# A graph kernel on one Trainium2 core: the second pass of the edges' ordering moved from the front stage into the edge stage

## Chip, cores and metric

One core of one Trainium2 chip. The time is device time in microseconds (us) of one execution of the program; lower is better.

## What is computed

Two graph layers over 50,000 nodes of width 128 and 50,000 edges (`src`, `dst`, sorted by `dst`). The first is attention over the edges with batch norms and an MLP, the second a convolution by degree. Cut to what matters here:

```python
h = relu(layernorm(x))
Q, K, V = h @ Wq, h @ Wk, h @ Wv;  E = edge_attr @ We          # 8 heads of 16
score = exp(clip((K[src] * Q[dst] / 4 * E).sum(-1), -5, 5))
wV, Z = segment_sum(V[src] * score, dst), segment_sum(score, dst)
y = batchnorm(h + wV / (Z + 1e-6))
x = x + batchnorm(y + relu(y @ W1 + b1) @ W2 + b2)
f = relu(layernorm(x))                                          # second layer
g = f * clip(out_degree, 1) ** -0.5
h_self  = segment_sum(g[src], dst);  h_inter = segment_sum(g[src] * f[dst], dst)
x = x + (h_self @ W_self + h_inter @ W_inter) * clip(in_degree, 1) ** -0.5 + f @ W_self
```

The second layer's sums walk the edges block by block of 256 destination nodes, so the program itself works out, on the chip, at which place of the ordered list each edge stands, and tables that say which tile of edges meets which block of nodes at which step.

## The kernel before

The program is a chain of stages, each with semaphores of its own and a barrier of all engines at its end (`Stage.__exit__`, L231 to L234): `prepare_stage` (the front), `edge_stages`, then five more over the nodes and the ordered edges. Edges stand in T = 391 tiles of 128 (the last of 80).

**Front (L320).** SP fills the table of the first layer's sums with zeros (L423, 26 transfers). The ordering has two passes. In the first, DVE makes a one-hot of the destination's block for each tile (`hot`, L526, 196 blocks, kept in `resident`) and PE counts them (L629); from the counts DVE makes `ends_row`, `base_high` and `base_low` (L531 to L552): where each block begins, tile by tile. In the second, per tile, PE puts three 196-column matmuls into `place_ps` (L652 to L654: both halves of the base, plus the count of the like edges ahead in the tile), DVE multiplies this by `hot` (L559, two tiles at a time) and ACT sums along the row into `place` (L464). Four PSUM banks are used in turn. Then DVE, with six matmuls and two transposes of PE, makes the step tables and `order_at` (L563 to L620). `order_at` is first read by `ordering` (L1580), in a later stage.

**Edge stage (L673).** 195 units of two tiles and one of a single tile, unrolled; each engine runs its own list of steps in order, in which `walk` (L120) gives each step a lag in units. POOL (L788) issues, per unit, four indirect gathers of node rows (L757: two tiles, two ends) and two indirect adds into the table (L763), each add only after the one before has landed (`rows_added`). DVE takes statistics of the gathered rows, ACT normalises them (L922), PE transposes and multiplies (L989 to L1006), DVE makes scores (L826 to L859) and messages (L871, L875), PE sums equal destinations (`group_up`, L1018), ACT copies these out (`group_sums`, L955), and POOL adds them. The lists before:

```python
walk(pool, EU, 2, [(0, gather_first), (4, add_first), (0, gather_second), (4, add_second)], ...)
walk(dve, EU, 2, [(4, score_and_compare), (2, stats), (2, one_hots), (4, messages), (2, mean_var)], ...)
walk(act, EU, 2, [(0, norm), (2, group_sums), (0, evacuate), (1, weights), (0, queries)], ...)
walk(pe, EU, 2, [(2, group_up), (1, turn_dst), (0, turn), (0, product), (0, count)], ...)
```

The waits that tie them: `gather_first` waits for ACT's `h` of two units before; `add_first` for `group_ready`; `messages` for the landing of the adds of two units before; `score_and_compare` for PE's transposes of `dst` and of the next unit's `attr`; `group_up` for `messages`. At the stage's end POOL waits until every add has landed (L790).

Of the kernel before, what the change touches and what calls it, by code (L numbers as in the profile page):

```python
# [25 lines left out]
FP16 = mybir.dt.float16  # L26
FP8 = mybir.dt.float8e4
# [5 lines left out]
P = 128  # L33
# [209 lines left out]
def build(nc, x, src, dst, edge_attr, Wq, Wk, We, Wv, bn1_g, bn1_b, W1, b1, W2, b2, bn2_g, bn2_b,  # L243
          W_self, W_inter, out):
    ctx = ExitStack()
    with ctx:
# [36 lines left out]
        with ExitStack() as merge:  # L283
# [10 lines left out]
            with ExitStack() as edges:  # L294
# [13 lines left out]
                k["ends_row"] = eb("ends_row", [P, B])  # L308

# [7 lines left out]
        output_stage(nc, k, out)  # L317


def prepare_stage(nc, k, src, dst, Wq, Wk, We, Wv, bn1_g, bn1_b, W1, b1, W2, b2, bn2_g, bn2_b, W_self, W_inter):  # L320
# [3 lines left out]
    with ctx:  # L324
# [3 lines left out]
        def sem(name):  # L328
# [10 lines left out]
        count_i = sb("count_i", [P, SPAN], I32)  # L339
        block_i = sb("block_i", [P, 2], I32)  # L340
        ends_i = sb("ends_i", [P, T], I32)
        ones = k["ones"]
        ones_h = sb("ones_h", [P, P], FP16)
        after_h = sb("after_h", [P, P], FP16)
        after_8 = sb("after_8", [P, P], FP8)
        ident_h = sb("ident_h", [P, P], FP16)
        band_h = sb("band_h", [P, 2 * P - 1], FP16)
        band = sb("band", [P, 2 * P - 1], FP8)
        hot = k["resident"].bitcast(FP8)[:, :, :].rearrange("p a n -> p (a n)")[:, 0:T * B]\
            .rearrange("p (t b) -> p t b", t=T)  # L350
# [6 lines left out]
        base_high = sb("base_high", [P, 4, B], FP16)  # L357
        base_low = sb("base_low", [P, 4, B], FP16)
        chosen = sb("chosen", [P, 4, 2, B])
        chosen_too = sb("chosen_too", [P, 4, B], FP16)  # L360
        place = sb("place", [P, T])
        place_i = sb("place_i", [P, T], I32)
        place_low = sb("place_low", [P, T], I32)
        ends_col = sb("ends_col", [P, 2])
        final_i = sb("final_i", [P, 2], I32)
        final_col = sb("final_col", [P, 2])
        row_i = sb("row_i", [P, B], I32)
        passed = sb("passed", [P, 2, SPAN], FP16)
        block_row = sb("block_row", [P, SPAN])
        step_block = sb("step_block", [P, SPAN], I32)  # L370
        step_tile = sb("step_tile", [P, SPAN], I32)
# [12 lines left out]
        base_ready, placed, chosen_ready, place_ready = (  # L384
            sem("base_ready"), sem("placed"), sem("chosen_ready"), sem("place_ready"))
        ends_ready, ends_turned, passed_ready, passed_counted = (
            sem("ends_ready"), sem("ends_turned"), sem("passed_ready"), sem("passed_counted"))
        until_ready, until_counted = sem("until_ready"), sem("until_counted")
# [5 lines left out]
        place_ps = [bank[c][:, 0:2 * B].rearrange("p (j b) -> p j b", j=2) for c in range(4)]  # L394
        ends_ps = bank[4]
        passed_ps = [bank[5][:, 0:SPAN // 2], bank[6][:, 0:SPAN // 2]]
        until_ps = bank[7][:, 0:T]
        PAIRS = (T + 1) // 2
# [13 lines left out]
        with nc.Block() as block:  # L412
# [36 lines left out]
            @block.scalar  # L449
            def _(act):  # L450
                for to, of in weight_loads:
                    act.dma_start(to, of).then_inc(weights_loaded, 16)

                for c in range(4):
                    act.wait_ge(counted, c + 1)
                    act.activation(tally[:, c, :], count_ps[c], ACT.Copy).then_inc(tally_ready, 1)

                for t in range(T):
                    q, j = t // 2, t % 2
                    if j == 0:  # L460
                        act.wait_ge(chosen_ready, q + 1)
                    if t >= 4:
                        act.wait_ge(place_ready, t - 3)
                    act.activation(chosen_too[:, t % 4, :], chosen[:, q % 4, j, :], ACT.Copy,  # L464
                                   accum_out=place[:, t:t + 1]).then_inc(place_ready, 1)
                act.wait_ge(weights_loaded, 16 * len(weight_loads))

            @block.vector
            def _(dve):
# [7 lines left out]
                dve.memset(ends_col[:, :], 1e9)  # L477
# [61 lines left out]
                dve.tensor_copy(k["ends_row"][:, :], ends_row).then_inc(ends_ready, 1)  # L539
# [12 lines left out]
                dve.tensor_copy(base_low[:, :, :], piece_i[:, :, :]).then_inc(base_ready, 1)  # L552

                for q in range(PAIRS):
                    w = min(2, T - 2 * q)
                    dve.wait_ge(placed, q + 1)
                    if q >= 4:
                        dve.wait_ge(place_ready, 2 * (q - 3))
# [3 lines left out]
                dve.wait_ge(ends_turned, 1)  # L562
                dve.tensor_copy(ends_col[:, 0:1], ends_ps[:, 0:1])  # L563
                dve.tensor_copy(ends_col[0:B - P, 1:2], ends_ps[0:B - P, P:P + 1]).then_inc(chain, 1)
                dve.wait_ge(chain, next(n))
                dve.tensor_scalar(final_i[:, :], ends_col[:, :], float(P - 1), None, ALU.add).then_inc(chain, 1)
                dve.wait_ge(chain, next(n))
                dve.tensor_scalar(final_i[:, :], final_i[:, :], 7, None, ALU.logical_shift_right)\
                    .then_inc(chain, 1)
                dve.wait_ge(chain, next(n))  # L570
# [1338 lines left out]
```

## Time and profile before

| what | value |
|---|---|
| median of 3 runs | 3846.99 us (3846.95 to 3847.21) |
| the profiled execution | 3845.38 us, its span 3843.6 us |
| busy share of the span | POOL 65%, DVE 67%, PE 67%, ACT 49% |
| mean granted clock of TensorE | 0.784 |
| second pass and tables in the front | 107.47 to 256.02 us |
| edge stage | 256.9 to about 2051 us |

The median lies 1.6 us above the profiled execution. Shares of the whole span are averages over seven stages with different limits, so the argument reads each stage by its own windows. Most matmuls of the edge stage are in float32.

### The profile page before, as it was taken

To read this page: it belongs to the slowest core of one execution; us is meant where nothing else is said; L and a number is where in the kernel's file an instruction comes from. 1 tells how busy PE (TensorE), PEld (TensorE's weight loads), DVE (VectorE), ACT (ScalarE), POOL (GpSimd) and SP (SyncE) were. 2 spreads that over 40 slices of the span, in tenths; PEclk is the share of its full clock that TensorE was granted. 3 is DMA by queue.
4 is the path that set the end of the run, shared out by engine and by line. 5 is a ranking of instruction groups with operands and counts; after the bars stand their busy time and mean duration, and the time that the engine had idled before them with its cause. 6 is when DMAs were issued, how large, how long until landed. Compare 5 with 4: busy or idle time off the path is not lost. (4 is left out here: it accounts for less than half of the span.)

```text
span 3843.6 us, 63288 instructions
## 1 busy us (share of the span) xinstructions
PE 2559.5 (67%) x12933; PEld 1893.9 (49%) x12933; DVE 2566.0 (67%) x9742; ACT 1881.2 (49%) x5510; POOL 2499.2 (65%) x2263
## 2 busy tenths in 40 slices
PE   4866666666666666666662335999433577887898
PEld 3644455454545544555451222444222456677888
DVE  9775555555555555555556997666788444556998
ACT  0863333333333333333335886444699312346887
POOL 0027777777777777777775776777571477775343
PEclk9987776767787777777775556999655589999999
DMA  7003333333333333333334574034479423344576
GB/s 312 2 22 61 61 61 60 61 61 60 61 61 60 61 60 61 62 60 61 60 57 141 175 257 150 4 114 152 152 251 374 138 73 95 117 136 137 163 250 224
DMA packets 288195, 435.05 MB, mean 113 GB/s; under 512 B 58830, under 2 KB 135790, under 8 KB 284594
## 3 DMA queue, kind: packets, MB, share of 16 engines
q1 hardware_dynamic: 165232, 299.69, 23.2%
q0 software_dynamic: 106336, 106.13, 15.8%
q10 hardware_dynamic: 16354, 26.27, 1.9%
q8 instruction: 90, 1.47, 0.2%
q14 instruction: 183, 1.50, 0.1%
HBM read 253.23 MB, written 178.64 MB: 112 GB/s over the span
## 5 line engine op out<-in xcount | busy, mean ns | idle before, releaser
L757 POOL DMA_INDIRECT rows_in<-in_x_dram,ends x782 | 767.3, 981 | 494.9 <-POOLq L233 253.4
L763 POOL DMA_INDIRECT table<-group,target x391 | 630.2, 1612 | 145.0 <-issue 126.3
L922 ACT ACTIVATE h<-rows_in,negmean 128x128 f32<-128x128 f32 (+1 forms) x782 | 249.8, 390 | 500.9 <-DVE negmean L810 500.9
L1713 PE MATMUL bank<-e_g,e_hot 128*128 x2344 | 395.5, 319 | 124.6 <-DVE e_hot L1674 111.6
L1584 POOL DMA_INDIRECT order<-pair,order_at x391 | 374.5, 958 | 156.8 <-issue 131.3
L1654 POOL DMA_INDIRECT e_g<-g,e_order x391 | 375.1, 959 | 121.9 <-issue 105.4
L1002 PE MATMUL bank<-Wkv,hT 128*128 128x256 f32 (+1 forms) x782 | 358.8, 553 | 142.4 <-ACT hT L949 142.4
L1018 PE MATMUL bank<-message,same 128*128 128x144 f32 (+1 forms) x782 | 181.9, 365 | 402.6 <-DVE message L875 402.6
L1713 PEld LDWEIGHTS bank<-e_g,e_hot 128*128 128x128 f32 x2344 | 335.3, 209 | 185.1 <-issue 166.2
L1674 DVE TENSOR_SCALAR e_hot<-e_wide,e_key,block_base 128x256 f32<-128x256 f32 x586 | 262.7, 449 | 240.9 <-PE bank L1713 102.4
L799 DVE BATCH_NORM_STATS2 stat<-rows_in 128x6 f32<-128x128 f32 (+1 forms) x782 | 170.6, 281 | 376.0 <-DMA rows_in<-in_x_dram,ends 376.0
L1018 PEld LDWEIGHTS bank<-message,same 128*128 128x128 f32 (+1 forms) x782 | 130.5, 227 | 503.2 <-DVE message L875 503.2
L914 ACT ACTIVATE q<-bank 128x256 f32<-128x256 f32 x196 | 75.0, 382 | 423.3 <-PE bank L1006 423.3
L1002 PEld LDWEIGHTS bank<-Wkv,hT 128*128 128x128 f32 (+1 forms) x782 | 165.0, 262 | 211.6 <-ACT hT L949 211.6
L1232 PE MATMUL bank<-ident,b_h 128*128 128x128 f32 x392 | 108.8, 433 | 224.8 <-POOL b_h L1138 224.8
L1783 POOL TENSOR_TENSOR f_total<-f_hs,f_h 128x512 f32<-128x512 f32 x98 | 124.5, 1270 | 201.4 <-DVE f_hs L1827 201.4
L1691 ACT ACTIVATE e_acc<-bank 128x256 f32<-128x256 f32 x196 | 75.0, 383 | 349.5 <-PE bank L1713 346.9
L989 PE MATMUL bank<-ident,h 128*128 128x128 f32 (+1 forms) x782 | 186.4, 383 | 82.4 <-ACT h L922 81.9
L826 DVE TENSOR_TENSOR same<-bank,dst_f 128x256 f32<-128x256 f32 x196 | 83.0, 424 | 233.0 <-PE bank L982 231.4
L1004 PEld LDWEIGHTS bank<-Wq,hT 128*128 128x128 f32 (+1 forms) x782 | 211.4, 270 | 47.7
L1573 PE MATMUL bank<-ident,d_zn 128*128 128x128 f32 x392 | 108.9, 434 | 177.9 <-ACT d_zn L1486 177.7
L1004 PE MATMUL bank<-Wq,hT 128*128 128x128 f32 (+1 forms) x782 | 203.8, 354 | 0.0
(228 smaller groups left out, 7186.9 us busy)
## 6 DMA issues: line engine op xcount, KB each, us to landing
table<-a_zeros SPq DMA_DIRECT2D x26, 1084.5 KB
b_acc<-table SPq DMA_DIRECT2D x97, 288.0 KB
attr<-in_edge_attr_dram SPq DMA_DIRECT2D x195, 128.0 KB
b_xg<-in_x_dram SPq DMA_DIRECT2D x97, 256.0 KB
d_xg<-in_x_dram SPq DMA_DIRECT2D x97, 256.0 KB
g<-d_g SPq DMA_DIRECT2D x97, 256.0 KB, 3.9
sums<-e_acc ACTq DMA_DIRECT2D x97, 256.0 KB
f_total<-sums SPq DMA_DIRECT2D x97, 256.0 KB
```

What stands on the lines that cost most here:

```text
L757: pool.indirect_dma_start(rows_in[0:s.rows, s.slot, j, end, :], None, x, bass.IndirectOffsetOnAxis(ends[0:s.rows, 2 * s.index + j, end:end ...
L763: pool.indirect_dma_start(table, bass.IndirectOffsetOnAxis(target[0:s.rows, 2 * s.index + j:2 * s.index + j + 1], 0), group[0:s.rows, s.sl ...
L799: last = dve.bn_stats(stat[0:s.rows, s.slot, a, :], rows_in[0:s.rows, s.slot, a // 2, a % 2, :])
L922: last = act.activation(h[0:r, s.slot, a, :], rows_in[0:r, s.slot, a // 2, a % 2, :], ACT.Relu, bias=negmean[0:r, s.slot, a:a + 1])
L989: last = pe.transpose(rowsT[:, a, 0:r], h[0:r, s.slot, a, :], ident[0:r, 0:r])
L1002: pe.matmul(kv[s.slot][0:r, j, :, :].rearrange("p a f -> p (a f)"), hT[:, s.slot, 2 * j, 0:r], k["Wkv"][:, :], start=True, stop=True)
L1004: pe.matmul(qe[s.slot][0:r, j, 0, :], hT[:, s.slot, 2 * j + 1, 0:r], k["Wq"][:, :], start=True, stop=True)
L1018: last = pe.matmul(grp[0:r, j, :], same[0:r, s.slot, j, 0:r], message[0:r, s.slot, j, :], start=True, stop=True)
L1584: pool.indirect_dma_start(k["order"], bass.IndirectOffsetOnAxis(k["order_at"][0:r, t:t + 1], 0), k["pair"][0:r, t, :], None).then_inc(stor ...
L1654: pool.indirect_dma_start(g[0:r, t % GR, :], None, k["g"], bass.IndirectOffsetOnAxis(order[0:r, t, 0:1], 0)).then_inc(landed[t % GR], 16)
L1674: dve.tensor_scalar(hot[:, i % HR, :], wide[:, :], key[:, bass.ds(tile, 1)], k["block_base"][:, i:i + 1], ALU.subtract, ALU.is_equal)\
L1713: last = pe.matmul(spans[:, bass.ds(bank + 4 * c, 4), :].rearrange("p a n -> p (a n)"), hot[:, i % HR, c * P:(c + 1) * P], rows, start=Fal ...
```

## The change

The first pass stays in the front, which now ends with `base_low`. The second pass is put into the edge stage, two tiles per unit: on PE `put_first` between the transposes and the products and `put_second` after the count, on DVE `choose_first` ahead of the messages and `choose_second` ahead of the scores, on ACT `places` at the end of a unit. `place_ps` is now one 196-column strip for one tile, in the same PSUM bank as the group sums (`bank_group`), in place of four banks of two tiles each. For that `group_up` waits also for `choose_second`, and `put_first` for `group_sums`. The step tables and `order_at` follow at the end of the edge stage. DVE multiplies one tile at a time (391 instructions of 196 elements in place of 196, all but one of 392); PE's and ACT's instructions are the same in number and shape. No DMA and no POOL instruction is added or moved within its stage.

In `prepare_stage`, out of the blocks of ACT and DVE (PE's block loses L644 to L670 alike):

```diff
-                for t in range(T):
-                    q, j = t // 2, t % 2
...
-                    act.activation(chosen_too[:, t % 4, :], chosen[:, q % 4, j, :], ACT.Copy,
-                                   accum_out=place[:, t:t + 1]).then_inc(place_ready, 1)
...
-                dve.tensor_copy(base_low[:, :, :], piece_i[:, :, :]).then_inc(base_ready, 1)
-
-                for q in range(PAIRS):
...
-                    dve.tensor_tensor(chosen[:, q % 4, 0:w, :], place_ps[q % 4][:, 0:w, :],
-                                      hot[:, 2 * q:2 * q + w, :], ALU.mult).then_inc(chosen_ready, 1)
...
+                dve.tensor_copy(base_low[:, :, :], piece_i[:, :, :])
```

In `edge_stages`, the strip in PSUM, and then DVE, ACT and PE:

```diff
+        place_ps = bank_group[:, 2 * ROW:2 * ROW + B]
...
+                def choose(t):
+                    dve.wait_ge(placed, t + 1)
+                    if t >= 4:
+                        dve.wait_ge(place_ready, t - 3)
+                    dve.tensor_tensor(chosen[:, t % 4, :], place_ps, hot[:, t, :], ALU.mult)\
+                        .then_inc(chosen_ready, 1)
...
-                walk(dve, EU, 2, [(4, score_and_compare), (2, stats), (2, one_hots), (4, messages),
-                                  (2, mean_var)], EDGE_SIZES, unrolled=True)
+                walk(dve, EU, 2, [(4, choose_second), (4, score_and_compare), (2, stats), (2, one_hots),
+                                  (3, choose_first), (4, messages), (2, mean_var)], EDGE_SIZES, unrolled=True)
 
                 dve.wait_ge(counted, EU + 1)
                 dve.tensor_copy(k["out_deg"][:, :], hist_ps)
+
+                dve.wait_ge(ends_turned, 1)
+                dve.tensor_copy(ends_col[:, 0:1], ends_ps[:, 0:1])
...
+                def places(s):
+                    for t in range(2 * s.index, 2 * s.index + s.tiles):
+                        act.wait_ge(chosen_ready, t + 1)
+                        if t >= 4:
+                            act.wait_ge(place_ready, t - 3)
+                        act.activation(chosen_too[:, t % 4, :], chosen[:, t % 4, :], ACT.Copy,
+                                       accum_out=place[:, t:t + 1]).then_inc(place_ready, 1)
...
                     pe.wait_ge(message_ready, s.done)
+                    pe.wait_ge(chosen_ready, min(2 * s.index + 4, T))
...
+                def put(t):
+                    c, tt = t // P, t % P
+                    if t:
+                        pe.wait_ge(chosen_ready, t)
+                    only = ident_h[:, tt:tt + 1].broadcast_to([P, P])
+                    pe.matmul(place_ps, only, base_high[:, c, :], start=True, stop=False)
+                    pe.matmul(place_ps, only, base_low[:, c, :], start=False, stop=False)
+                    pe.matmul(place_ps, after_8[:, :], hot[:, t, :], start=False, stop=True).then_inc(placed, 1)
+
+                def put_first(s):
+                    if s.had(2):
+                        pe.wait_ge(group_ready, s.index - 1)
+                    put(2 * s.index)
...
-                walk(pe, EU, 2, [(2, group_up), (1, turn_dst), (0, turn), (0, product), (0, count)],
+                walk(pe, EU, 2, [(2, group_up), (1, turn_dst), (0, turn), (0, put_first), (0, product), (0, count),
+                                 (0, put_second)],
                      EDGE_SIZES, unrolled=True)
+                pe.wait_ge(message_ready, EU + 1)
+                pe.transpose(ends_ps[:, 0:P], k["ends_row"][:, 0:P], ident[:, :])
...
```

TensorE (PE), one unit of the edge stage before, from the group sums (`message,same`) over the transposes of `dst_f`, `attr` and `h` and the products to the count (`hot_hi,hot_lo`):

```order
L1018 MATMUL bank<-message,same 128x144 x2
L971 MATMUL bank<-ident,dst_f 128x128 x2
L982 MATMUL bank<-ident,attr 128x128 x2
L989 MATMUL bank<-ident,h 128x128 x4
L1002 MATMUL bank<-Wkv,hT 128x256
```

The same place in the changed kernel, with its own line numbers:

```order
L1007 MATMUL bank<-message,same 128x144 x2
L959 MATMUL bank<-ident,dst_f 128x128 x2
L970 MATMUL bank<-ident,attr 128x128 x2
L977 MATMUL bank<-ident,h 128x128 x4
L1026 MATMUL bank<-base_high,ident_h 128x196
L1027 MATMUL bank<-base_low,ident_h 128x196
L1028 MATMUL bank<-resident,after 128x196
L990 MATMUL bank<-Wkv,hT 128x256
```

Three matmuls of `put_first` now stand between the transposes of `h` and the first product. The end of the unit in the changed kernel, from the count to the next unit's group sums:

```order
L1016 MATMUL bank<-hot_hi,hot_lo 128x392 x2
L1026 MATMUL bank<-base_high,ident_h 128x196
L1027 MATMUL bank<-base_low,ident_h 128x196
L1028 MATMUL bank<-resident,after 128x196
L1007 MATMUL bank<-message,same 128x144 x2
```

Three more, of `put_second`, now stand where the next group sums followed the count directly. VectorE (DVE), from the second tile's one-hots over the messages and the statistics to the first step of the scores, before:

```order
L892 TENSOR_SCALAR hot_lo<-count_h,src_lo 128x128
L894 TENSOR_SCALAR hot_hi<-count_h,src_hi 128x392
L871 TENSOR_TENSOR wr<-message,rstd 128x16
L875 TENSOR_TENSOR message<-bank,wr 128x128 x2
L807 BN_AGGR mv<-stat 128x2 x4
L810 TENSOR_SCALAR negmean<-mv 128x4
L826 TENSOR_TENSOR same<-bank,dst_f 128x256
```

And in the changed kernel:

```order
L796 TENSOR_SCALAR hot_lo<-count_h,src_lo 128x128
L798 TENSOR_SCALAR hot_hi<-count_h,src_hi 128x392
L806 TENSOR_TENSOR chosen<-bank,resident 128x196
L775 TENSOR_TENSOR wr<-message,rstd 128x16
L779 TENSOR_TENSOR message<-bank,wr 128x128 x2
L711 BN_AGGR mv<-stat 128x2 x4
L714 TENSOR_SCALAR negmean<-mv 128x4
L806 TENSOR_TENSOR chosen<-bank,resident 128x196
L730 TENSOR_TENSOR same<-bank,dst_f 128x256
```

One multiplication (`choose_first`) stands ahead of the messages, the other (`choose_second`) between the statistics and the scores.

## Rows read from the trace of the kernel before

**Rows 1.** Timeline, both ends of the second pass (start us, us, instruction)

```profile
106.90 0.57 DVE L552 CAST a_base_low<-a_piece_i 128x784 f16<-128x784 int32 x1
...
255.46 0.56 DVE L619 SCALAR_TENSOR_TENSOR order_at<-a_place_low,a_place_i 128x391 int32<-128x391 int32 x1
...
256.90 3.13 SPq L748 DMA_DIRECT2D attr<-in_edge_attr_dram  x3
```

**Rows 2.** Window of 2 us: end of the zero fill (last: DMA share, GB/s)

```profile
76.00:78.00 2.00, 0.86 (x8) 0.63 (x8) 2.00 (x2) 0.00 (x0) 0.00 (x0) 1.00 0.05 22
```

**Rows 3.** Waits of POOL, 280 to 2000 us (total us, times, longest us)

```profile
POOL rows_in L757 <- issue: 231.8, 761, 0.3
POOL rows_in L757 <- ACT h L922: 1.6, 1, 1.6
```

**Rows 4.** Lines of POOL, 280 to 2000 us (busy, mean | idle)

```profile
L757 POOL DMA_INDIRECT rows_in<-in_x_dram,ends x762 | 748.2, 982 | 233.4 <-issue 231.8 <-ACT h L922 1.6
L763 POOL DMA_INDIRECT table<-group,target x380 | 613.1, 1613 | 125.4 <-issue 125.4
```

**Rows 5.** Window of 800 us: busy PE, PEld, DVE, ACT, POOL, clock, DMA, GB/s

```profile
1000.00:1800.00 800.00, 520.32 (x2302) 399.07 (x2302) 467.90 (x2562) 300.75 (x970) 632.97 (x531) 0.75 0.33 61
```

**Rows 6.** Lines, 107 to 257 us: DVE, one tile multiplied

```profile
L559 DVE TENSOR_TENSOR a_chosen<-bank,resident 128x196 f32<-128x196 f32 x1 | 0.4, 363 | 0.1
```

**Rows 7.** Lines of DVE, 280 to 2000 us

```profile
L799 DVE BATCH_NORM_STATS2 stat<-rows_in 128x6 f32<-128x128 f32 x764 | 166.6, 281 | 363.0 <-DMA rows_in<-in_x_dram,ends 363.0
L892 DVE TENSOR_SCALAR hot_lo<-count_h,src_lo 128x128 f16<-128x128 f16 x382 | 123.8, 324 | 0.0
L894 DVE TENSOR_SCALAR hot_hi<-count_h,src_hi 128x392 f16<-128x392 f16 x382 | 133.1, 349 | 0.0
L826 DVE TENSOR_TENSOR same<-bank,dst_f 128x256 f32<-128x256 f32 x191 | 81.1, 424 | 225.0 <-PE bank L982 225.0
L871 DVE TENSOR_TENSOR wr<-message,rstd 128x16 f32<-128x16 f32 x191 | 33.3, 174 | 97.3 <-DMA table<-group,target 96.6
```

**Rows 8.** Timeline of one unit: DVE, PE, ACT, POOL

```profile
1005.49 0.17 DVE L810 TENSOR_SCALAR negmean<-mv 128x4 f32<-128x4 f32 x1
...
1005.22 0.76 PE L1018 MATMUL bank<-message,same 128*128 128x144 f32 x4 [0.62 <-DVE message L875]
...
1005.69 1.28 ACT L922 ACTIVATE h<-rows_in,negmean 128x128 f32<-128x128 f32 x4 [1.32 <-DVE negmean L810]
1007.30 0.39 ACT L955 ACTIVATE group<-bank 128x288 f32<-128x288 f32 x1
...
1011.83 0.98 POOL L757 DMA_INDIRECT rows_in<-in_x_dram,ends  x1 [0.30 <-issue]
...
1014.39 1.61 POOL L763 DMA_INDIRECT table<-group,target  x1 [0.30 <-issue]
```

**Rows 9.** Timeline, POOL: a gather as the edge stage starts, adds at its end

```profile
261.67 0.94 POOL L757 DMA_INDIRECT rows_in<-in_x_dram,ends  x1 [0.30 <-issue]
...
2035.96 1.55 POOL L763 DMA_INDIRECT table<-group,target  x1 [2.14 <-DMA table<-group,target]
2040.15 1.45 POOL L763 DMA_INDIRECT table<-group,target  x1 [2.64 <-DMA table<-group,target]
```

**Rows 10.** Timeline of PE at the lower clock, two half units

```profile
1036.78 1.22 PE L1002 MATMUL bank<-Wkv,hT 128*128 128x256 f32 x2 [0.69 <-ACT hT L949]
...
1041.84 1.33 PE L1018 MATMUL bank<-message,same 128*128 128x144 f32 x4 [0.63 <-DVE message L875]
...
1045.57 0.70 PE L1002 MATMUL bank<-Wkv,hT 128*128 128x256 f32 x2 [0.69 <-ACT hT L949]
```

**Rows 11.** Timeline, DVE and SP: first table step, edge stage end, next stage

```profile
244.18 0.15 DVE L563 COPY a_ends_col<-bank 128x1 f32<-128x1 f32 x1
...
2031.99 0.55 DVE L904 COPY out_deg<-bank 128x392 f32<-128x392 f32 x1
...
2051.23 0.33 SPq L1106 DMA_DIRECT2D b_xg<-in_x_dram  x1
```

More of the change, by code:

```diff
@@ L393, in prepare_stage @@
         total_ps = bank[0][:, 0:B]
[L394 to L398, printed above, removed]
         weight_loads = [
@@ L562, in _ @@
[L562 to L569, printed above, removed]
@@ L570, in _ @@
-                dve.wait_ge(chain, next(n))
-                dve.tensor_scalar(final_col[:, :], final_i[:, :], 1.0, None, ALU.max).then_inc(chain, 1)
-                dve.wait_ge(chain, next(n))
-                dve.tensor_tensor(final_col[:, :], final_col[:, :], block_i[:, :], ALU.add).then_inc(chain, 1)
-                dve.wait_ge(chain, next(n))
-                for c in range(2):
-                    last = dve.tensor_scalar(passed[:, c, :], count_i[:, :], final_col[:, c:c + 1], None, ALU.is_ge)
@@ new lines, in _ @@
+                dve.tensor_scalar(final_i[:, :], final_i[:, :], 7, None, ALU.logical_shift_right)\
+                    .then_inc(chain, 1)
+                dve.wait_ge(chain, next(n))
+                dve.tensor_scalar(final_col[:, :], final_i[:, :], 1.0, None, ALU.max).then_inc(chain, 1)
+                dve.wait_ge(chain, next(n))
+                dve.tensor_tensor(final_col[:, :], final_col[:, :], block_i[:, :], ALU.add).then_inc(chain, 1)
+                dve.wait_ge(chain, next(n))
+                for c in range(2):
+                    last = dve.tensor_scalar(passed[:, c, :], count_i[:, :], final_col[:, c:c + 1], None, ALU.is_ge)
@@ new lines, in _ @@
+                last.then_inc(passed_ready, 1)
+                dve.wait_ge(passed_counted, 1)
+                for c in range(2):
+                    last = dve.tensor_copy(block_row[:, c * (SPAN // 2):(c + 1) * (SPAN // 2)], passed_ps[c])
+                last.then_inc(chain, 1)
+                for c in range(2):
+                    last = dve.tensor_scalar(passed[:, c, 0:T], ends_i[:, :], ends_col[:, c:c + 1], None, ALU.is_ge)
+                last.then_inc(until_ready, 1)
+                dve.wait_ge(chain, next(n))
@@ new lines, in _ @@
+                dve.tensor_scalar(k["block_base"][:, :], block_row[:, :], -float(WIDE), None, ALU.mult)
+                dve.tensor_copy(step_block[:, :], block_row[:, :])
+                dve.tensor_tensor(step_tile[:, :], count_i[:, :], block_row[:, :], ALU.subtract).then_inc(chain, 1)
+                dve.wait_ge(chain, next(n))
+                dve.scalar_tensor_tensor(k["steps"][:, 0, :], step_block[:, :], float(TILES), step_tile[:, :],
+                                         ALU.mult, ALU.add).then_inc(chain, 1)
@@ new lines, in _ @@
+                dve.wait_ge(chain, next(n))
+                dve.tensor_scalar(step_tile[:, :], step_tile[:, :], GR - 1, None, ALU.bitwise_and)
+                dve.tensor_scalar(step_block[:, :], step_block[:, :], BR - 1, None, ALU.bitwise_and)\
+                    .then_inc(chain, 1)
+                dve.wait_ge(chain, next(n))
+                dve.scalar_tensor_tensor(k["steps"][:, 1, :], step_block[:, :], float(GR), step_tile[:, :],
+                                         ALU.mult, ALU.add)
@@ L906, in _ @@
+                dve.wait_ge(chain, next(n))
+                dve.tensor_scalar(place_i[:, :], place_i[:, :], 7, None, ALU.logical_shift_right).then_inc(chain, 1)
+                dve.wait_ge(chain, next(n))
+                dve.scalar_tensor_tensor(k["order_at"][:, :], place_low[:, :], float(T), place_i[:, :],
+                                         ALU.mult, ALU.add).then_inc(chain, 1)
             @block.scalar
```

187 lines of the change are left out of this document (80 added, 107 removed).

## The prediction

> **What bounds the kernel now.** I read by stage, the front first, then the edge stage, the only two stages that the change touches.
>
> In the front, the last result of the first pass (`base_low`) is there at 106.90 + 0.57 = 107.47 us, the last of the tables (`order_at`) at 255.46 + 0.56 = 256.02, and the next stage's first transfer follows at 256.90 [rows 1]. So the second pass and the tables stand 148.55 us on the path alone. Nothing else holds the front that long: in the window 76 to 78 us the zero fill of the table is down to a DMA share of 0.05 and 22 GB/s [rows 2].
>
> In the edge stage, from 280 to 2000 us, POOL waited for another engine once, 1.6 us, and all its other idle time is issue, at most 0.3 us before a gather [rows 3]. Its gathers were busy 748.2 us and idle 233.4 before, its adds 613.1 and 125.4 [rows 4]: together 1720.1 us of a window of 1720. So POOL is the bound, and a unit of four gathers (762 / 4 = 190.5 units) takes 9.03 us. The others have room: from 1000 to 1800 us PE was busy 520 us, DVE 468, ACT 301 of 800, at a mean granted clock of 0.75 [rows 5], that is about half the time at 1.2 and half at 2.4 GHz.
>
> **The change part by part.** It leaves POOL's list as it is and puts DVE's, ACT's and PE's pass beside it.
>
> *Removed from the front:* 148.55 us, the whole stretch, because DVE ends the front in either form [rows 1]. I expect the same 0.9 us of barrier behind it.
>
> *Multiplications on DVE.* 391 of one tile, 363 ns each [rows 6], 0.73 us per unit. DVE idles per unit 363.0 / 191 = 1.90 us for the gathered rows, 1.18 for PE's transposes (`same`, L826) and 0.51 for the landed adds (`wr`, L871) [rows 7]. `choose_first` falls into the 0.51, `choose_second` into the 1.18, each shorter than its gap. So nothing of it is on the path: 0. Were the cover gone, 0.73 us x 196 = 143 us would come in.
>
> *Sums on ACT.* Two per unit at its end, where ACT waits for the next statistics; ACT is busy 301 of 800 us [rows 5]. 0.
>
> *The new wait of `group_up`.* In the unit shown it began at 1005.22, on the messages; now it also needs `choose_second`, which stands behind the mean and variance: 1005.49 + 0.17 + 0.36 = 1006.02, so 0.8 us later [rows 8]. Behind it on PE stand the transposes of `dst` and `attr`, for which DVE's scores wait, and then those of `h`. DVE takes the 0.8 out of the 1.90 that it waits for the gathers. Does POOL feel it? The group sums were copied by 1007.30 + 0.39 = 1007.69, and the add that needs them starts at 1014.39: 6.7 us of room. `h` was ready at 1005.69 + 1.28 = 1006.97, and the gather that reuses its rows starts at 1011.83: 4.9 us [rows 8]. So 0.
>
> *Matmuls on PE.* Six per unit. In the front the whole pass took (244.18 - 107.47) / 391 = 0.35 us per tile, with everything [rows 1, 11], so `put_first` and `put_second` cost PE at most 0.35 each at the higher clock, twice that at the lower. `put_first` falls where PE waits 0.69 us for `hT` [rows 10]. 0 while PE has room; the price without it is in the first rival.
>
> *POOL beside a busier DVE.* This the trace does not show directly. A gather took 0.94 us while DVE had nothing to do at the stage's start and an add 1.55 at its end [rows 9], against means of 982 and 1613 ns [rows 4]: 42 ns x 782 + 63 ns x 391 = 57 us that POOL now pays beside a DVE busy 58% [rows 5], 5.3 us per unit. The multiplications add 0.73, 14% more: at most 8 us, if each microsecond of DVE costs the same. The lower end is 0. I take 2, nearer to nothing, because what is seen to collide is the one-hot compares: 128 elements take 324 ns where 392 take 349 in the same operation [rows 7].
> The Trainium skill (SBUF — State Buffer, § Who interferes with whom) has it that a VectorE instruction with at most one SBUF input, outside the two-port modes, does not contend with GpSimd. The multiplication reads PSUM and one SBUF tile, so by that rule this term is 0 and the time 2 us less. The same section says that copies and tensor-scalar operations in a two-port mode block GpSimd fully; no run here shows it for the tables, which would meet POOL's last adds.
>
> *The tables at the stage's end.* DVE's last step before was over at 2031.99 + 0.55 = 2032.54; the chain of tables took 256.02 - 244.18 = 11.84 us in the front [rows 1, 11]. With 1 us for PE's two transposes ahead it ends near 2045.4, and with the 0.9 of the barrier the next stage could start at 2046.3. It started at 2051.23 [rows 11], because POOL's last adds are issued at 2035.96 and 2040.15 [rows 9] and must land. So the tables are covered by 4.9 us: 0. Below nothing it can't be; above, 0 to 1 us if table steps hold up an add.
>
> *Filling the stage.* The first units have no slack from POOL's queue yet; 0 to 2 us, I take 0.
>
> **Sum.** 3845.38 - 148.55 + 2 = 3698.8 for the profiled execution, which stands 1.6 us under the median; so **3700.5 us**.
>
> **Rivals.**
>
> *PE's chain becomes the bound.* At the lower clock a unit's PE work went from 1036.78 to 1041.84 - 0.63 = 1041.21, product to count, 4.43 us, and from 1041.84 to 1045.57, group sums to product, 3.73 [rows 10]: 8.16. Now 0.70 of `put_second` and 0.36 of `choose_second`, on which the next group sums wait, plus some 0.1 for the semaphores, come in between: 9.3 against POOL's 9.03. Were the clock low throughout, 0.3 us x 196 = 57 us would come back: 3757. For it: the wait is a closed turn, PE to DVE to PE, twice per unit. Against: the mean clock is 0.75 [rows 5], and POOL's 4.9 us of room take up some 16 low units in a row. It decides from 9.03 us of PE turn on. Chance 0.07.
>
> *DVE's new work holds POOL.* If each multiplication keeps POOL from working for its whole length, 391 x 0.363 = 142 us come back, and the tables, holding the last adds in the same way, 11.8: 153.8 against 148.55 saved, **3852**, slower than before. It decides from (148.55 - 11.84) / 391 = 0.35 us per multiplication. For it: POOL's instructions are longer beside DVE than alone [rows 4, 9]. Against: 5.3 us of DVE per unit now cost POOL only 57 / 196 = 0.29, a twentieth of their length. Chance 0.05.
>
> *The tables aren't hidden.* The change then moves less than it says: if what delays the next stage to 2051.23 comes after DVE too, the 11.84 + 1 us of tables stand on the path again: 3713. For it: the trace does not say what fills the time after the last add. Against: the front's barrier took 0.9 us [rows 1]. Chance 0.06.
>
> **How the numbers follow.** The forecast has 0.82, the rivals 0.07, 0.05 and 0.06. A measurement of this kernel can tell about 0.2%, 8 us, from no change. Faster by more: the forecast, the first and the third rival, 0.95; slower by more: most of the second, 0.04; within: 0.01, where it holds POOL not quite so long. The range: below, 2 us for the collision term and some 6 for one-hots that now meet fewer gathers, 3692; above, 6 more of the collision term, 1 and 2 of end and start, and the tables at 12.8, 3722. It leaves out most of the first rival and all of the second, about 0.1.
>
> **What would show it.** Right: the edge stage starts near 108 us; POOL's waits there are again issue alone, its unit 9.03 us, gathers 980 to 990 ns; the idle time of `wr` and `same` on DVE shrinks by about 0.36 each per unit or moves into the gathers' wait; the next stage starts some 148 us earlier. Wrong: POOL waits for ACT's `h` or for group sums (first rival); gathers or adds clearly longer (second); DVE's `order_at` after the last add has landed (third).

## The result, and the profile after

The changed kernel takes **3697.26 us** (3693.57 to 3701.33, 4 runs) against 3846.97 (3845.83 to 3847.21, 4 runs): ratio 0.961, 95% interval 0.960 to 0.963, 149.7 us faster. Forecast was 3700.5, between 3692 and 3722. The profiled execution of the changed kernel took 3701.33 us (span 3698.5), the longest of the four; against that of before the span is 145.1 us shorter. In the lines, PE is TensorE (PEld its weight loads), DVE VectorE, ACT ScalarE, POOL GpSimd and SP SyncE.

The timeline of the changed kernel, both ends of the edge stage (start us, us, instruction):

```profile
106.92 0.57 DVE L527 CAST base_low<-a_piece_i 128x784 f16<-128x784 int32 x1
108.26 0.82 SPq L652 DMA_DIRECT2D attr<-in_edge_attr_dram  x2
109.08 1.13 POOL L661 DMA_INDIRECT rows_in<-in_x_dram,ends  x1 [104.80 <-POOLq L233]
...
1896.97 1.62 POOL L667 DMA_INDIRECT table<-group,target  x1 [2.64 <-DMA table<-group,target]
...
1902.29 0.56 DVE L883 SCALAR_TENSOR_TENSOR order_at<-place_low,place_i 128x391 int32<-128x391 int32 x1
1908.24 0.33 SPq L1128 DMA_DIRECT2D b_xg<-in_x_dram  x1
```

The front's last result is `base_low`, as before, but now the edge stage's first transfer follows it at once: 108.26 us in place of 256.90 [rows 1], 148.64 earlier. At the other end the last add of POOL is issued at 1896.97, the tables end at 1902.29 + 0.56 = 1902.85, and the next stage starts at 1908.24.

What POOL waited for, 130 to 1852 us (total us, times, longest us), against [rows 3]:

```profile
POOL rows_in L661 <- issue: 231.6, 760, 0.3
POOL table L667 <- issue: 124.3, 374, 1.2
POOL table L667 <- DMA table<-group,target: 4.1, 5, 1.1
POOL rows_in L661 <- ACT h L902: 1.9, 1, 1.9
```

Issue is still nearly all. New against that execution of before are 4.1 us, in five adds, that waited for the add ahead of them to land.

Lines of POOL, DVE and PE in the same stretch (busy us, mean ns | idle before), against [rows 4, 7]:

```profile
L661 POOL DMA_INDIRECT rows_in<-in_x_dram,ends x761 | 746.9, 981 | 233.5 <-issue 231.6 <-ACT h L902 1.9
L667 POOL DMA_INDIRECT table<-group,target x380 | 613.6, 1615 | 128.8 <-issue 124.3 <-DMA table<-group,target 4.1 <-DVE target L756 0.3
...
L703 DVE BATCH_NORM_STATS2 stat<-rows_in 128x6 f32<-128x128 f32 x760 | 165.7, 280 | 211.8 <-DMA rows_in<-in_x_dram,ends 211.0
L806 DVE TENSOR_TENSOR chosen<-bank,resident 128x196 f32<-128x196 f32 x382 | 134.5, 352 | 0.0
L798 DVE TENSOR_SCALAR hot_hi<-count_h,src_hi 128x392 f16<-128x392 f16 x381 | 131.3, 345 | 0.0
L796 DVE TENSOR_SCALAR hot_lo<-count_h,src_lo 128x128 f16<-128x128 f16 x380 | 119.3, 314 | 0.0
L730 DVE TENSOR_TENSOR same<-bank,dst_f 128x256 f32<-128x256 f32 x191 | 80.9, 424 | 335.2 <-PE bank L970 324.3 <-PE bank L959 10.9
L775 DVE TENSOR_TENSOR wr<-message,rstd 128x16 f32<-128x16 f32 x191 | 33.0, 173 | 37.5 <-DMA table<-group,target 36.9
...
L1007 PE MATMUL bank<-message,same 128*128 128x144 f32 x764 | 178.1, 368 | 236.5 <-DVE message L779 234.1 <-issue 1.4 <-DVE chosen L806 1.1
L1026 PE MATMUL bank<-base_high,ident_h 128*128 128x196 f16 x382 | 110.7, 290 | 312.1 <-DVE chosen L806 306.0
```

Gathers and adds last what they lasted: 981 and 1615 ns against 982 and 1613. A POOL unit is 1722 / (761 / 4) = 9.05 us (9.03). DVE's 382 multiplications take 134.5 us and none starts after idle time. DVE's idle time moved: before `stats` (L703) 211.8 us where it was 363.0, before `wr` (L775) 37.5 where it was 97.3, but before `same` (L730) 335.2 where it was 225.0. On PE the second placing (L1026) waits 306 us for the first one's multiplication, and `group_up` (L1007) waits 236.5. The profile puts 234.1 of these down to the messages (L779), but those had long been done. One unit on DVE and PE:

```profile
1002.22 0.49 DVE L779 TENSOR_TENSOR message<-bank,wr 128x128 f32<-128x128 f32 x2
...
1003.11 0.36 DVE L806 TENSOR_TENSOR chosen<-bank,resident 128x196 f32<-128x196 f32 x1
1003.57 0.73 PE L1007 MATMUL bank<-message,same 128*128 128x144 f32 x4 [1.30 <-DVE message L779]
...
1004.35 0.38 PE L970 MATMUL bank<-ident,attr 128*128 128x128 f32 x2
1004.83 0.42 DVE L730 TENSOR_TENSOR same<-bank,dst_f 128x256 f32<-128x256 f32 x1 [1.36 <-PE bank L970]
```

The messages end at 1002.71, `choose_second` ends at 1003.47, and `group_up` starts at 1003.57. In all units from 130 to 1850 us it starts 0.09 to 0.15 us behind `choose_second` and at least 0.85 behind the messages; in the kernel before, it started 0.05 behind the messages. So the multiplication releases it in every unit, and the transposes behind it on PE, for which `same` waits, come that much later.

The window of 800 us that answers to [rows 5] (busy PE, PEld, DVE, ACT, POOL, then granted clock):

```profile
850.00:1650.00 800.00, 507.47 (x2821) 396.37 (x2822) 510.94 (x2729) 367.55 (x1326) 630.89 (x530) 0.86 0.34 61
```

DVE went up from 468 to 511 us, ACT from 301 to 368, and PE, with six more matmuls per unit, went *down* from 520 to 507, as its granted clock is 0.86 of 2.4 GHz instead of 0.75.

Where the 145.1 us came from: the front is 148.6 shorter, the edge stage 5.7 longer (108.26 to 1908.24 = 1800.0, before 256.90 to 2051.23 = 1794.3), all that follows 2.1 shorter.

### The profile page after: what moved, and what is told of

Read it like the earlier page. It is cut to its first block and busy times, and to the rows that moved or that the text cites. A ratio compares the mean times of both kernels' runs of the same rounds, so it can differ in the third digit from the quotient of the medians.

```text
span 3698.5 us, 64066 instructions
## 1 busy us (share of the span) xinstructions
PE 2412.5 (65%) x12933; PEld 1805.2 (49%) x12933; DVE 2563.4 (69%) x9937; ACT 1891.1 (51%) x5510; POOL 2501.3 (68%) x2263
## 5 line engine op out<-in xcount | busy, mean ns | idle before, releaser
L1007 PE MATMUL bank<-message,same 128*128 128x144 f32 (+1 forms) x782 | 182.9, 368 | 252.1 <-DVE message L779 249.7
L990 PE MATMUL bank<-Wkv,hT 128*128 128x256 f32 (+1 forms) x782 | 293.1, 461 | 74.8 <-ACT hT L929 74.8
L703 DVE BATCH_NORM_STATS2 stat<-rows_in 128x6 f32<-128x128 f32 (+1 forms) x782 | 170.5, 280 | 223.4 <-DMA rows_in<-in_x_dram,ends 222.6
L730 DVE TENSOR_TENSOR same<-bank,dst_f 128x256 f32<-128x256 f32 x196 | 82.9, 423 | 342.1 <-PE bank L970 329.6
L1026 PE MATMUL bank<-base_high,ident_h 128*128 128x196 f16 x391 | 113.3, 290 | 315.5 <-DVE chosen L806 309.3
L1007 PEld LDWEIGHTS bank<-message,same 128*128 128x128 f32 (+1 forms) x782 | 136.3, 236 | 293.5 <-DVE message L779 293.5
L1026 PEld LDWEIGHTS bank<-base_high,ident_h 128*128 128x128 f16 x391 | 42.8, 109 | 412.0 <-DVE chosen L806 384.3
L990 PEld LDWEIGHTS bank<-Wkv,hT 128*128 128x128 f32 (+1 forms) x782 | 137.3, 220 | 133.6 <-ACT hT L929 133.6
L1254 PEld LDWEIGHTS bank<-ident,b_h 128*128 128x128 f32 x392 | 70.0, 217 | 258.2 <-POOL b_h L1160 183.4
L1395 PE MATMUL bank<-c_y,W 128*128 128x512 f32 x392 | 186.4, 599 | 8.4 <-ACT c_y L1342 8.4
```

What stands on the lines that cost most here:

```text
L703: last = dve.bn_stats(stat[0:s.rows, s.slot, a, :], rows_in[0:s.rows, s.slot, a // 2, a % 2, :])
L990: pe.matmul(kv[s.slot][0:r, j, :, :].rearrange("p a f -> p (a f)"), hT[:, s.slot, 2 * j, 0:r], k["Wkv"][:, :], start=True, stop=True)
L1007: last = pe.matmul(grp[0:r, j, :], same[0:r, s.slot, j, 0:r], message[0:r, s.slot, j, :], start=True, stop=True)
L1254: last = pe.transpose(banks[s.bank][:, j * r:(j + 1) * r], h1[0:r, s.slot, j, :], k["ident"][0:r, 0:r])
L1395: last = pe.matmul(up[s.bank][c][:, 0:w], k["W1"][:, c * D:(c + 1) * D], y[:, s.slot, 0:w], start=True, stop=True)
```

## The experiments

The theory: POOL's list of gathers and adds alone sets the edge stage, so the pass is free beside it, and the tables are free behind it. Rivals: the multiplications hold POOL; PE's turn of waits is close to binding; the small growth of the stage is the pass's doing.

### The same kernel again

No edit.

> The changed kernel as it is, once more, for its spread and for a second profile. Theory (the pass is covered by POOL): 0.961 of the time before, 3693 to 3702 us, and in the edge stage POOL waits for issue alone but for a few late landings of adds. The first four times lay in two groups, 3693.6 and 3694.4 against 3700.1 and 3701.3; the first profile is one of the longer ones and shows 4 us in which POOL waited for an add to land between the units, which the profile before does not. If these late landings make the spread, a profile of a shorter execution shows none or few of them. If the extra 4 us come from slower gathers or adds beside a busier DVE, every profile shows them and the means stand above 982 and 1613 ns.

Measured: 3696.43 us (3693.89 to 3698.0). Its profile, of a 3696.43 us run, has nine late landings of adds, 5.9 us, more than the first profile's five in a longer run. So, by these two profiles, late landings are not what makes one run of this kernel longer than another. Gathers and adds are not clearly slower than before either, with means of 979 and 1615 ns.

### The tables back in the front

```diff
+                dve.tensor_copy(ends_col[:, 0:1], ends_ps[:, 0:1])
...
+                dve.tensor_copy(k["finals"][:, 0:B], row_i[:, :])
```

These lines, and PE's part of them, move from `edge_stages` into `prepare_stage` behind `base_low`; `order_at` stays at the end of the edge stage.

> The step tables go back to the front's end, behind base_low; the second pass and order_at stay in the edge stage. Theory (the tables are hidden at the stage's end behind POOL's last adds and its 6.9 us drain): the front ends some 10 us later (the chain took 254.28 - 244.18 = 10.1 us) and nothing comes back at the other end, so 3697 + 10 = 3707 us, 3703 to 3711. Rival (the tables stand on the path at the stage's end as well): it only moves them, 3697 us.

Measured: 3708.94 us (3706.97 to 3710.3), 12.5 more than the changed kernel. Timeline of this kernel, the first table step and the edge stage's first transfer and gather:

```profile
107.00 0.15 DVE L545 COPY a_ends_col<-bank 128x1 f32<-128x1 f32 x1
...
118.47 0.81 SPq L720 DMA_DIRECT2D attr<-in_edge_attr_dram  x2
119.29 1.13 POOL L729 DMA_INDIRECT rows_in<-in_x_dram,ends  x1 [115.02 <-POOLq L233]
```

The edge stage starts 10.2 us later than in the changed kernel (118.47 against 108.26) and lasts as long without the tables, 1799.8 us to the next stage's first transfer, as with them, 1800.0 and 1798.8 in the two profiles. So at the end of the edge stage the tables are free. The other 2 us of the 12.5 are within the spread of runs of one kernel. What covers them there is seen in the changed kernel, in the instructions of the line that closes the edge stage's block (count, ns, start):

```profile
L644 POOLq DRAIN  x1: 6922/6922/6922, 1900.4 to 1900.4; - x1
```

After its last add POOL's queue shows a drain of 6.9 us, to 1907.3, and the next stage starts 0.9 us later. DVE is done at 1902.85, so the cover is 1908.24 - 0.9 - 1902.85 = 4.5 us (forecast 4.9). The drain starts at 1900.4, after POOL's wait for the last add to land, so the landing itself was over 2.4 us before DVE was done and alone would not have covered the tables.

### Every multiplication twice

```diff
+                    dve.tensor_tensor(again[:, t % 4, :], place_ps, hot[:, t, :], ALU.mult)
                     dve.tensor_tensor(chosen[:, t % 4, :], place_ps, hot[:, t, :], ALU.mult)\
```

> Each of DVE's 391 multiplications is done twice, the first time into a spare tile. Theory (covered, and hardly any collision): 0 to 2 us more than the changed kernel, 3697 to 3699. Rival by share of DVE's busy time: the same 14% more again, up to 8 us, 3705. Rival DVE holds POOL for each multiplication's length: 391 x 0.35 = 137 us more, 3834.

Measured: 3701.61 us (3700.71 to 3702.05), 5.2 more than the changed kernel run again (3696.43, on the same chip), above the 0 to 2 of the theory and within the 8 of the rival that goes by DVE's busy time. Lines of DVE, 130 to 1852 us:

```profile
L807 DVE TENSOR_TENSOR again<-bank,resident 128x196 f32<-128x196 f32 x382 | 135.0, 353 | 0.5 <-PE bank L1030 0.5
L808 DVE TENSOR_TENSOR chosen<-bank,resident 128x196 f32<-128x196 f32 x382 | 133.0, 348 | 0.1
```

DVE does 135 us more, and its wait for the gathers falls from 211.0 to 154.8 us. At most 5 us reach the time, 13 ns of each 352. POOL is not held for a multiplication's length, which would have given 137. The profiles place less than 5 us in the edge stage: it lasts 1800.5 us here against 1800.0 and 1798.8. The rest of the difference between the profiled runs lies mostly behind that stage, where the edit changes nothing.

### Every placing matmul twice

```diff
+                    for _ in range(2):
                         pe.matmul(place_ps, only, base_high[:, c, :], start=True, stop=False)
```

> The three matmuls of each tile's strip are issued twice, so PE has six more per unit, 0.7 us at the higher clock and 1.4 at the lower. Theory (POOL bounds and has room of some 5 us per unit behind it): unchanged within 2 us, 3697. Rival (PE's closed turn with DVE is the bound or just under it): the unit grows by 0.3 to 0.7 us, 60 to 137 us more, 3757 to 3834, and POOL waits for h or for group sums.

Measured: 3697.79 us (3696.06 to 3699.46), 1.4 more than the changed kernel, within its spread. PE had room for twice the placing matmuls.

### The kernel before once more

No edit.

> The kernel before, unchanged, for a second profile of its edge stage. In the five profiles with the moved pass the stage from POOL's first gather to its last add is 1785.2 to 1788.3 us (and 1786.1 with fewer one-hots on VectorE), with 5 to 9 adds' landings waited for; in the one profile of before 1782.4 with none. Theory (the pass beside POOL costs the stage some 4 us): again 1781 to 1783.5 us and no late landing. Rival (the difference is between executions, not between kernels): 1784 to 1788 us, or some late landings. The time itself 3845 to 3847 us.

Measured: 3845.06 us (3843.69 to 3847.59, 10 runs). POOL's waits for its adds, 280 to 2000 us:

```profile
POOL table L763 <- issue: 124.5, 377, 1.2
POOL table L763 <- DMA table<-group,target: 0.9, 3, 0.3
```

First gather to last add, worked out from POOL's timeline, is 1782.5 us here and 1782.4 in the first profile. The profiles with the moved pass, the two versions of the front further below included, give 1785.2 to 1788.3, so the stage did get 2.7 to 5.9 us longer. But late landings are no mark of the change: three are here too.

### The tables alone

The kernel before, with the table steps at the end of the edge stage as in the change, and the second pass and `order_at` left in the front.

```diff
                 dve.tensor_copy(base_low[:, :, :], piece_i[:, :, :]).then_inc(base_ready, 1)
...
-                dve.tensor_copy(ends_col[:, 0:1], ends_ps[:, 0:1])
...
-                dve.tensor_copy(k["finals"][:, 0:B], row_i[:, :])
```

> The kernel before with the step tables alone moved to the end of the edge stage; the second pass stays in the front. Theory (the tables cost about 12 us in the front and nothing at the end; the edge stage's extra 4 to 6 us in the changed kernel come from the pass beside it): 3834 us (3832 to 3836), the edge stage as long as before and hardly an add that POOL waits for to land. Rival (the late landings come with another start of the stage, or with anything that is not the pass): the stage is 4 to 6 us longer all the same, 3838 to 3840 us, with 5 to 9 late landings in its trace.

Measured: 3838.22 us (3835.55 to 3841.53, 10 runs), 7.3 less than before where the theory had 12, the rival's time but not its reason, as will be seen. Timeline of DVE in the front of this kernel:

```profile
238.07 6.64 DVE L551 TENSOR_TENSOR a_chosen<-bank,resident 128x392 f32<-128x392 f32 x10
246.71 0.36 DVE L554 CAST a_place_i<-a_place 128x391 int32<-128x391 f32 x1 [2.01 <-ACT a_chosen_too L456]
```

Without the tables DVE waits 2.01 us for ACT's last sums, and POOL's first gather comes 7.6 us earlier (250.11 against 257.72), not 12: in the kernel before part of the tables stood beside ACT's remaining sums. With the pass gone from the front as well (the tables-in-front run above) they cost their whole length. The profiled run, the longest of the ten, shows 1785.05 us from first gather to last add with two late landings of 0.6 us: some 2.5 us more than before without any of the pass. So how much of the stage's growth is the pass's stays open.

### With less work on POOL: one add per unit

Before and changed kernel, each with the second tile's add left out, so that half of the first layer's sums are missing.

```diff
-                walk(pool, EU, 2, [(0, gather_first), (4, add_first), (0, gather_second), (4, add_second)],
+                walk(pool, EU, 2, [(0, gather_first), (4, add_first), (0, gather_second)],
```

> The kernel before with POOL's add of the second tile's messages left out in every unit, so that half of the first layer's sums are missing. Theory: POOL's chain bounds the edge stage, and an add with its gap is 1.61 + 0.33 = 1.94 us of a unit of about 9.15 us; without it the unit is 7.2 us if no other engine holds it, 195 units x 1.94 = 379 us less, about 3467 us (3450 to 3480). Rival: TensorE's and VectorE's loop through the unit binds at some length between 7.2 and 9.1 us; the time then lies between 3480 and 3846 us, and the idle share of POOL shows it.

> The changed kernel with the same add left out, half of the first layer's sums missing. Theory: with two microseconds less of POOL in a unit the moved pass is still covered, and the change is worth about the same 145 us as in the full kernel: some 3322 us where the kernel before comes to 3467. Rival: the pass's 0.69 us of multiplications a unit (2 x 345 ns) and the loop between TensorE and VectorE around its one buffer are only free because POOL is so slow; with the shorter unit they lie on the path, 195 units x 0.69 us = 135 us come back, and the change is worth 10 to 60 us.

Measured: 3457.14 us (3451.63 to 3459.1) and 3322.25 (3322.18 to 3324.46), each close to its theory. The change is worth 134.9 us here, 15 less than in the full kernel. A POOL unit (four gathers) is 7.06 us in the one and 7.14 in the other. POOL's wait for ACT's `h`, 400 to 1200 us, in the one and in the other:

```profile
POOL rows_in L757 <- ACT h L922: 17.5, 40, 0.9
```

```profile
POOL rows_in L661 <- ACT h L902: 52.3, 112, 1.2
```

In the kernel before it waits so in 40 of 113 units, in the changed one in all 112, 0.47 us each. POOL's cover is used up.

### With no adds on POOL

Both kernels with both adds left out: the first layer's sums are missing altogether. DVE's wait for the adds before `messages` becomes one for the group sums.

```diff
-                walk(pool, EU, 2, [(0, gather_first), (4, add_first), (0, gather_second), (4, add_second)],
+                walk(pool, EU, 2, [(0, gather_first), (0, gather_second)],
...
-                        dve.wait_ge(rows_added, slot_added)
+                        dve.wait_ge(grouped, s.ago(2))
```

> The kernel before with both of POOL's adds left out in every unit (the first layer's sums are missing altogether). POOL then has 4 x (0.97 + 0.30) = 5.1 us in a unit, and in e8_before_one_add it already waited 38 us for the other engines at 7.1 us a unit. Expected: the unit is set by the loop of TensorE, VectorE and ScalarE, 6.2 to 6.9 us, 3300 to 3430 us.

> The changed kernel with both adds left out. Theory: without POOL as cover the pass's multiplications (2 x 345 ns a unit, 195 units, 135 us) lie in VectorE's loop, and the change is worth 149 - 135, some 0 to 40 us: 3290 to 3322 us if the loop of e9_after_one_add, 7.1 us a unit, stays what binds. Rival: the loop that then binds does not go through the multiplications (it goes by the gathers' landing and ScalarE's h), and the change is still worth over 100 us.

Measured: 3242.05 us (3241.06 to 3244.96) and 3311.27 (3309.39 to 3312.21). **The change now makes the kernel 69.2 us slower.** The kernel before came out 58 us below the range expected. The changed one lies inside its range of 3290 to 3322, but for that the change is worth less than the 0 to 40 expected. The waits from 400 to 1200 us, before and then changed:

```profile
POOL rows_in L757 <- ACT h L920: 156.3, 134, 1.2
DVE same L825 <- PE bank L980: 114.1, 134, 0.9
```

```profile
POOL rows_in L661 <- ACT h L900: 267.0, 114, 2.7
DVE same L729 <- PE bank L968: 156.1, 114, 1.7
```

By POOL's gathers, 133.75 units of 5.98 us went through in 800 us before, and 113.5 of 7.05 with the change: 1.07 us more in each. Both have POOL waiting in every unit, and DVE never waits for the gathered rows, so the loop of the other engines is what is measured. The multiplications, on DVE in the changed kernel:

```profile
L804 DVE TENSOR_TENSOR chosen<-bank,resident 128x196 f32<-128x196 f32 x227 | 81.2, 358 | 0.0
```

are 0.71 us per unit, but each overlaps its neighbours on DVE: busy in all, DVE is 4.99 us per unit before and 5.52 with the change (667.4 / 133.75 and 626.7 / 113.5), 0.53 more. DVE's wait for PE's transposes before `same` grew from 114.1 / 134 = 0.85 us to 156.1 / 114 = 1.37, 0.52 more. Together that is 1.05 of the 1.07. The longer wait comes from `group_up`, which stands on PE ahead of those transposes: here too it starts 0.10 us behind `choose_second` and 0.86 behind the messages, where it starts 0.05 behind the messages without the pass. This is read from the timelines; no run takes that wait out.

In these two profiles the edge stage lasts 1188.7 and 1407.0 us. So 218 us came in, of which 195.5 units x 1.07 are 209, and 148 were saved in the front.

### A third, then a quarter, of the front's one-hots on ACT

What bounds the front after the change is DVE with the one-hots of the first pass (L501, 49 groups of eight tiles, 83.3 us). One group in three, and then one in four, is made on ACT:

```diff
+                    for j in range(w):
+                        last = act.activation(square[:, done % 2, j, :], k["count_h"][:, 0:B], ACT.Square,
+                                              bias=less[:, 8 * g + j:8 * g + j + 1])
...
+                    act.activation(hot[:, 8 * g:8 * g + w, :], square[:, done % 2, 0:w, :], ACT.Relu,
+                                   bias=ones[:, 0:1], scale=-1.0, saturate=False).then_inc(act_hot, 1)
...
+                    if t // 8 % 4 == 1:
+                        continue
```

> The changed kernel with one group of eight tiles in three of the front's tile one-hots made by ScalarE (Square with the tile's number as bias, then Relu of one less the square) in place of VectorE. Theory: after the change the front ends with VectorE's one-hots, about 1.70 us for each group of eight tiles and 83 us of them; with a third of the groups on ScalarE some 25 us go from VectorE's stretch, the front's end moves from about 108 us to about 82 us, and the time falls to about 3672 us (3668 to 3680). Floor: the zero fill on POOL, whose stores landed at 77.6 us. Rival: ScalarE's nine activations to a group are slower than VectorE's stretch and TensorE waits for them, so that the front gets no shorter: 3695 to 3720 us.

Measured: 3689.49 us (3688.42 to 3690.3): 7 us of the 25, outside the theory's range and the rival's. The front's lines in this kernel, 0 to 100 us:

```profile
L526 DVE TENSOR_TENSOR resident<-a_high,count_h 128x1568 fp8e4<-128x1568 f16 (+1 forms) x33 | 56.0, 1775 | 0.0
L452 ACT ACTIVATE a_square<-count_h,a_less 128x196 f32<-128x196 f16 x128 | 46.1, 443 | 0.0
L456 ACT ACTIVATE resident<-a_square,ones 128x1568 fp8e4<-128x1568 f32 x16 | 25.6, 1602 | 0.5
L531 DVE COPY a_total<-bank 128x196 f32<-128x196 f32 x1 | 0.4, 361 | 21.1 <-PE bank L577 21.1
```

ACT made its 16 groups in 46.1 + 25.6 = 72 us, longer than DVE its 33 in 56, and DVE then waited 21.1 us for the totals that PE could only form after ACT's last group. The Trainium skill (ScalarE: Activation LUTs, § What ACT_TABLE_LOAD costs) gives 280 ns plus 0.833 ns per element for an activation whose bias is a pointer. That makes an estimate of 443 ns for 196 elements, and the trace agrees, 443.

> As e5_onehots_on_act, with one group in four (12 of 49) on ScalarE in place of one in three (16). In the trace of e5 a group takes ScalarE 8 x 443 + 1602 = 5.15 us and VectorE 1.78 us, ScalarE was done last, and VectorE waited 21.1 us for the totals. Theory: 12 groups take ScalarE 62 us and the other 37 VectorE 66 us, so that both end near 82 us, the front ends at about 90 us against 98.6, and the time is 8 us below e5's, about 3681 us (3678 to 3684). Rival (TensorE, which takes the groups in order, waits for a late ScalarE group and the front ends no earlier than e5's): 3688 to 3690 us.

Measured: **3677.80 us** (3676.12 to 3678.97, 5 runs), ratio to before 0.956 (0.955 to 0.957), 3 us better than expected and just below the range. Lines of the front, 0 to 90 us, and the timeline of its end:

```profile
L526 DVE TENSOR_TENSOR resident<-a_high,count_h 128x1568 fp8e4<-128x1568 f16 (+1 forms) x37 | 62.9, 1780 | 0.0
L452 ACT ACTIVATE a_square<-count_h,a_less 128x196 f32<-128x196 f16 x96 | 34.6, 443 | 0.0
L456 ACT ACTIVATE resident<-a_square,ones 128x1568 fp8e4<-128x1568 f32 x12 | 19.2, 1602 | 0.4
```

```profile
86.37 0.57 DVE L552 CAST base_low<-a_piece_i 128x784 f16<-128x784 int32 x1
```

Now 12 groups take ACT 54 us and 37 take DVE 63; `base_low` ends at 86.94 us, 20.5 earlier than in the changed kernel. This version is 19.5 us faster than the changed kernel and 168 faster than before.

## Why the prediction was right, and where its steps were not

- **The front, -148.55.** -148.64 by the first transfer. Shown.
- **Multiplications, 0.** The place was half wrong. The gap before `wr` closed as said (0.51 to 0.20 us per unit), but the one before `same` did not shrink: it grew from 1.18 to 1.76 (335.2 / 191). `choose_second` cannot fall into that gap, since `same` waits for transposes that stand on PE behind `group_up`, and `group_up` now waits for `choose_second`; the prediction's own step on `group_up` says so, and was not carried back. What took the work in was the wait for the gathers (1.90 to 1.11). The sum stayed 0 because POOL binds, and with 135 us more of it at most 5 us came in.
- **`group_up`'s wait, 0.** Right in each part: it stands 0.81 us later behind the messages (0.86 against 0.05; forecast 0.8), DVE's wait for the gathers is 0.79 shorter, and POOL did not feel it.
- **Sums on ACT, 0.** ACT's `h` held POOL once, 1.9 us, as it did before. No run took the sums away or doubled them.
- **Matmuls, 0, and PE's turn of 9.3 us (first rival).** Twice the placing matmuls changed nothing. The loop of the changed kernel is 7.05 us where POOL does not bind, at the full granted clock; at the lower level it was not measured. The forecast kept the mean clock of 0.75, and it rose.
- **POOL beside DVE, +2 (0 to 8).** The durations did not move, so the mechanism named did not show, though the at most 5 us of the doubled multiplications lie in its bounds. The stage grew by 2.7 to 5.9 us in another form, partly by adds that landed late. What follows the edge stage took 1787.9 to 1791.6 us in the seven profiles with the moved pass, 1792.4 and 1790.9 before, and by the medians (-149.7 against -148.6) the two cancel. This term is too small for these runs to size. That the sum came within 3.2 us of the measurement is partly luck: the 2 us stand for something that was not seen, and the growth of the edge stage was partly offset by a shorter time behind it.
- **Tables, 0.** Shown by the edge stage, which is as long with them as without, and by the time that they cost in the front. The cover is not what was forecast, the landing of the last adds, but POOL's drain behind it, which also fills the gap that the third rival left open. The sign named for that rival, `order_at` after the last add has landed, did occur (1902.85 against 1900.4 at the latest), and the tables were covered all the same.
- **The price if the cover is gone, 143 us.** This was mis-sized. It came to 209 in the units, 218 in the whole stage. DVE's added busy time is only half of it. The other half is DVE's longer wait before `same`, behind a `group_up` that starts 0.8 us later; the prediction has that delay, but its price left it out. The 218 us are more than the front gives back: the slower outcome of the second rival comes not when DVE holds POOL, but when POOL stops holding the others.

What stays open: why the edge stage takes 3 to 6 us longer, why the granted clock rose, and what the stage without adds would take without `group_up`'s new wait.

## What to carry to other kernels

Work taken off a serial stage and put beside a queue that binds is free only up to that queue's margin over the loop of the others: 9.05 against 7.05 us per unit here, and the same change gained 150 us with the margin, 135 with most of it gone, and lost 69 without it. Measure that margin by taking work off the binding engine in both versions, and look where the moved work closes a turn of waits between two engines, as its price is more than its busy time. Where an engine waits for two things at once, compare the ends of both with its start, as the profile may name the one that had long been done. Once the stage has shrunk, look for what bounds it now: a quarter of the one-hots on an idle engine gave 19.5 us more, a third only 7.

## What the runs showed of the hardware that was not expected

- The granted clock in the middle of the edge stage was 0.75 before and 0.86 with six more small matmuls per unit (PE busy 520 and 507 of 800 us); without POOL's adds it was 1.00 in both kernels (PE busy 560 and 552). 1.00 is the level of 2.4 GHz; at 0.75 half the time was at 1.2. No run separates the cause.
- POOL's drain behind the last accumulating add takes 6.92 us in both kernels; those of the other stages' blocks take between 0.89 us, in the front, and 15.9 in the changed kernel.
- Some adds land later than the two gathers between them take, so POOL waits now and then: none and three times in two profiles of the same kernel before.
- The one-hot compare of 128 elements on DVE took a mean 324 ns in the kernel before, 251 with one add per unit less on POOL and 243 without adds. This fits the prediction's reading that the compares are what collides with POOL's work; the runs do not separate how.
